# Latent attention: both heads of a tile as 64-row score products, with the former tile's values between scores and transposes

## The diff under test

Queries are kept once, with both heads in their natural rows, and the zeroed copies, the memsets and the per-tile fetch of queries go. A head's scores become products of 64 rows, one head in rows 0 to 63 and the other in rows 64 to 127, issued in turns. The unit becomes a tile with both heads; the loop is written out. TensorE's order becomes: scores of tile i+1, values of tile i-1, transposes of tile i. Scores have one buffer per head, exponentials and transposes two per head. The copy of the context transposes moves from VectorE to ScalarE, one for both heads. In the diff, the removed body of `latent_tokens`, is left out.

```diff
--- before.py
+++ after.py
@@ -1199,10 +1199,10 @@
 def latent_attention(nc, m, a):
     with ExitStack() as ctx:
         sb = lambda n, s: ctx.enter_context(nc.sbuf_tensor(f"lat_{n}", s, FP32))
-        kT = sb("kT", [DIM, BATCH + 1, L1_KEYS])
+        kT = sb("kT", [DIM, BATCH, L1_KEYS])
         v = sb("v", [PART, BATCH * 6, DIM])
-        qT = sb("qT", [DIM, (TILES + 2) * 2 * PART])
-        masked = sb("masked", [PART, ALLKEYS + KEYS])
+        qT = sb("qT", [DIM, TOKENS])
+        masked = sb("masked", [PART, ALLKEYS])
         latent_context(nc, m, a, kT, v, masked)
         latent_projections(nc, m, a, kT, v, qT, masked)
         latent_tokens(nc, m, kT, v, qT, masked)
@@ -1318,23 +1318,13 @@
         ss, rms, inv = sb("ss", [PART, 2, 16]), sb("rms", [PART, 2, 16]), sb("inv", [PART, 2, 16])
         ps_p = ctx.enter_context(nc.psum_tensor("latq_ps_p", [PART, 4, BLOCK], FP32))
         ps_t = ctx.enter_context(nc.psum_tensor("latq_ps_t", [PART, 2, BLOCK], FP32))
...
-        tiles = qT[:].rearrange("p (i h t) -> p i h t", h=2, t=PART)
         with nc.Block() as block:
             @block.sync
             def _(sp):
                 sp.dma_start(w[:], a["L1_xattn_WqkvT"]).then_inc(w_in, 16)
                 sp.wait_ge(w_in, 16)
-
-            @block.gpsimd
-            def _(pool):
-
-                for n, part in enumerate((kT[:, BATCH, :], masked[:, ALLKEYS:], tiles[64:128, :, 0, :], tiles[0:64, :, 1, :],
-                                          tiles[0:64, TILES:, 0, :], tiles[64:128, TILES:, 1, :])):
-                    if n:
-                        pool.wait_ge(zeroed, n)
-                    pool.memset(part, 0.0).then_inc(zeroed, 1)
 
             @block.tensor
             def _(pe):
@@ -1351,7 +1341,7 @@
                         mm.then_inc(p_ready, 1)
                     pe.wait_ge(normed, t + 1)
                     if t:
-                        pe.wait_ge(q_kept, 2 * t)
+                        pe.wait_ge(q_kept, t)
                     for j in range(4):
                         mm = pe.transpose(ps_t[:, 0, j * PART:(j + 1) * PART], qk[:, t % 2, j, 0:DIM], m.ident[:])
                     mm.then_inc(turned, 1)
@@ -1386,14 +1376,9 @@
                 step = lambda ins: (c.did(ins), c.wait())
                 step(dve.tensor_scalar(gain[:, 0:2, :], m.row("qn_g").unsqueeze(1).to_broadcast([PART, 2, L1_DH]), L1_DH ** -0.5, None, ALU.mult))
                 step(dve.tensor_copy(gain[:, 2:4, :], m.row("kn_g").unsqueeze(1).to_broadcast([PART, 2, L1_DH])))
-                dve.wait_ge(zeroed, 6)
-
                 def keep_queries(t):
                     dve.wait_ge(turned, 2 * t + 1)
-                    for h in range(2):
-                        part = slice(64 * h, 64 * h + 64)
-                        dve.tensor_copy(tiles[part, 4 * t:4 * t + 4, h, :],
-                                        ps_t[part, 0, :].rearrange("p (j t) -> p j t", j=4)).then_inc(q_kept, 1)
+                    dve.tensor_copy(qT[:, t * BLOCK:(t + 1) * BLOCK], ps_t[:, 0, :]).then_inc(q_kept, 1)
 
                 for t in range(BLOCKS):
                     dve.wait_ge(squares, t + 1)
@@ -1414,139 +1399,129 @@
 
 def latent_tokens(nc, m, kT, v, qT, masked):
 
...
     with ExitStack() as ctx:
         sb = lambda n, s: ctx.enter_context(nc.sbuf_tensor(f"lata_{n}", s, FP32))
         sem = lambda n: m.semaphore(nc, f"lata_{n}")
...
+        less, total, share = sb("less", [PART, 2, 2]), sb("total", [PART, 2, 2]), sb("share", [PART, 2, 2])
+        prob = sb("prob", [PART, 2, 2, L1_KEYS])
+        probT = sb("probT", [PART, 2, 2, 6, PART])
         ps_s = ctx.enter_context(nc.psum_tensor("lata_ps_s", [PART, 2, 2 * BLOCK], FP32))
         ps_a = ctx.enter_context(nc.psum_tensor("lata_ps_a", [PART, 2, BLOCK], FP32))
         ps_b = ctx.enter_context(nc.psum_tensor("lata_ps_b", [PART, BLOCK], FP32))
         ps_o = ctx.enter_context(nc.psum_tensor("lata_ps_o", [PART, BLOCK], FP32))
...
         CUT = [(c * PART, PART) for c in range(LAT_CHUNKS)] + [(SEQ, CTX_CHUNK), (SEQ + CTX_CHUNK, CTX_CHUNK)]
+        head = lambda h: slice(h * L1_DH, (h + 1) * L1_DH)
         with nc.Block() as block:
             @block.tensor
             def _(pe):
...
+                def scores(i):
+                    if i:
+                        pe.wait_ge(prob_ready, 2 * i)
+                    for at, count in ((0, SEQ), (SEQ, KEYS)):
+                        for h in range(2):
+                            mm = pe.matmul(ps_s[:, h, at:at + count], qT[head(h), i * PART:(i + 1) * PART],
+                                           kT[head(h), i // PER_BLOCK, at:at + count], start=True, stop=True)
+                            if at:
+                                mm.then_inc(s_ready, 1)
+
+                def turned(i):
+                    pe.wait_ge(prob_ready, 2 * i + 2)
+                    if i:
+                        pe.wait_ge(a_kept, 2 * i)
+                        pe.wait_ge(b_kept, i)
+                    for h in range(2):
+                        for c, (at, rows) in enumerate(CUT):
+                            out = ps_a[:, h, c * PART:(c + 1) * PART] if c < 4 else ps_b[0:rows, (2 * h + c - 4) * PART:(2 * h + c - 3) * PART]
+                            mm = pe.transpose(out, prob[:, i % 2, h, at:at + rows], m.ident[:])
                     mm.then_inc(t_ready, 1)
 
...
+                def weighted(i):
+                    pe.wait_ge(b_kept, i + 1)
+                    if i:
+                        pe.wait_ge(o_kept, 2 * i)
+                    for h in range(2):
+                        pe.wait_ge(a_kept, 2 * i + h + 1)
                         for c, (at, rows) in enumerate(CUT):
...
+                            mm = pe.matmul(ps_o[:, head(h)], probT[0:rows, i % 2, h, c, :], v[0:rows, i // PER_BLOCK * 6 + c, head(h)],
+                                           start=(c == 0), stop=(c == 5))
+                    mm.then_inc(pv_done, 1)
+
+                scores(0)
+                for i in range(TILES + 1):
+                    if i + 1 < TILES:
+                        scores(i + 1)
+                    if i:
+                        weighted(i - 1)
+                    if i < TILES:
+                        turned(i)
 
             @block.scalar
             def _(act):
...
+                def exponentials(i):
+                    if i >= 2:
+                        act.wait_ge(t_ready, i - 1)
+                        act.wait_ge(share_ready, i - 1)
+                    for h in range(2):
+                        act.wait_ge(less_ready, 2 * i + h + 1)
+                        nc.scalar.activation(prob[:, i % 2, h, :], ps_s[:, h, 0:L1_KEYS], ACT.Exp, bias=less[:, i % 2, h:h + 1],
+                                             accum_out=total[:, i % 2, h:h + 1]).then_inc(prob_ready, 1)
+
+                def keep_context(i):
+                    act.wait_ge(t_ready, i + 1)
+                    if i >= 2:
+                        act.wait_ge(pv_done, i - 1)
+                    nc.scalar.activation(probT[0:CTX_CHUNK, i % 2, :, 4:6, :], ps_b[0:CTX_CHUNK, :].rearrange("p (h c t) -> p h c t", h=2, c=2),
+                                         ACT.Copy).then_inc(b_kept, 1)
+
+                exponentials(0)
+                for i in range(TILES):
+                    keep_context(i)
+                    if i + 1 < TILES:
+                        exponentials(i + 1)
 
             @block.vector
             def _(dve):
...
+                def maxima(i):
+                    if i:
+                        dve.wait_ge(prob_ready, 2 * i)
+                    for h in range(2):
+                        n = 2 * i + h
+                        part = ps_s[:, h, SEQ:L1_KEYS]
+                        dve.wait_ge(s_ready, 2 * i + 2)
+                        dve.tensor_tensor(part, part, masked[:, i // PER_BLOCK * KEYS:(i // PER_BLOCK + 1) * KEYS], ALU.add).then_inc(mask_added, 1)
+                        dve.wait_ge(mask_added, n + 1)
+                        dve.tensor_reduce(less[:, i % 2, h:h + 1], ps_s[:, h, 0:L1_KEYS], AX.X, ALU.max, negate=True).then_inc(less_ready, 1)
+
+                def keep(i):
+                    dve.wait_ge(t_ready, i + 1)
+                    if i >= 2:
+                        dve.wait_ge(pv_done, i - 1)
+                    for h in range(2):
+                        dve.tensor_copy(probT[:, i % 2, h, 0:4, :], ps_a[:, h, :].rearrange("p (c t) -> p c t", c=4)).then_inc(a_kept, 1)
+
+                def over_sum(i):
+                    dve.wait_ge(prob_ready, 2 * i + 2)
+                    if i >= 2:
+                        dve.wait_ge(o_kept, 2 * i - 2)
+                    dve.reciprocal(share[:, i % 2, :], total[:, i % 2, :]).then_inc(share_ready, 1)
+
+                def keep_out(i):
+                    dve.wait_ge(pv_done, i + 1)
+                    dve.wait_ge(share_ready, i + 1)
+                    for h in range(2):
```

(57 more changed lines are left out.)

## What the kernel has to compute

```python
qn = rmsnorm(q, qn_g) * SCALE
kn = rmsnorm(k, kn_g)
attn = jnp.einsum('bhid,bhjd->bhij', qn, kn)
full_mask = jnp.pad(mask, ((0, 0), (0, m)), constant_values=True)
attn = jnp.where(full_mask[:, None, None, :], attn, -jnp.finfo(attn.dtype).max)
attn = jax.nn.softmax(attn, axis=-1)
out = jnp.einsum('bhij,bhjd->bhid', attn, v)
```

## The kernel as it stood

| What | Value |
|---|---|
| Time, median of 3 runs | 2049.74 us (2049.07 to 2050.72) |
| Profiled execution: time, span | 2054.8 us, 2053.0 us |
| `latent_tokens`, first score product to last division | 458.0 to 564.7 us |
| TensorE busy and granted clock, 470 to 550 us | 80.00 of 80.00 us, 1.00 |
| VectorE and ScalarE busy, 470 to 550 us | 64.35 and 23.57 of 80.00 us |
| Mask add; copy of 128x512; copy of 77x256; division of 128x64 | 326, 681, 409 and 280 ns |
| Copy of queries, 64x512 (8 of them) | 688 ns |
| Memsets on GpSimd in `latent_projections` | 6, 5.5 us in all |

### Its profile

How to read it: one execution, slowest core, us unless ns; L and a number is a source line. 1 busy time by engine, 2 the same in 40 slices (tenths; PEclk the granted TensorE clock), 3 DMA queues, 4 the chain that set the end, 5 groups by cost and what they waited for, 6 DMA issues and landing times. The chain is left out here.

```text
span 2053.0 us, 29911 instructions
## 1 busy us (share of the span) xinstructions
PE 1726.3 (84%) x9382; PEld 1325.4 (65%) x9382; DVE 1320.1 (64%) x3596; ACT 849.5 (41%) x2043; POOL 298.6 (15%) x297
## 2 busy tenths in 40 slices
PE   5277875359949999799995899999799999959998
PEld 2165654238836665488884566666599999946664
DVE  5977751657855663627776666765588888855553
ACT  3645553232224444445554333322433333345443
POOL 3275561010020000014445000000000000020000
PEclk8589888579979999999997999999899999979999
DMA  3000000000048789100004754751100000031111
GB/s 101 0 12 1 1 1 0 10 4 0 0 124 152 154 159 153 53 1 0 0 0 139 156 118 79 137 123 44 38 1 0 0 0 0 0 109 42 41 39 40
DMA packets 58243, 104.29 MB, mean 51 GB/s; under 512 B 9247, under 2 KB 13447, under 8 KB 58152
## 3 DMA queue, kind: packets, MB, share of 16 engines
q1 hardware_dynamic: 56872, 101.61, 22.2%
q10 hardware_dynamic: 1280, 1.59, 0.3%
HBM read 100.75 MB, written 2.42 MB: 50 GB/s over the span
## 5 line engine op out<-in xcount | busy, mean ns | idle before, releaser
L487 PE MATMUL L_ffn_ps_acc<-L_ffn_hidden,L_ffn_down 128*128 128x512 f32 x792 | 407.9, 599 | 19.9 <-ACT L_ffn_hidden L545 10.1
L261 PE MATMUL L_ffn_ps_h<-L_ffn_x_high,L_ffn_up_high 128*128 128x512 f32 x528 | 365.2, 692 | 0.0
L1084 ACT ACTIVATE L_xattn_prob<-L_xattn_ps_s,L_xattn_less 128x154 f32<-128x154 f32 (+1 forms) x394 | 200.0, 516 | 297.7 <-DVE L_xattn_share L1126 211.1
L1050 PE MATMUL L_xattn_ps_o<-L_xattn_values,L_xattn_probT 128*128 128x128 f32 (+3 forms) x1920 | 245.7, 275 | 0.0
L1050 PEld LDWEIGHTS L_xattn_ps_o<-L_xattn_values,L_xattn_probT 128*128 128x128 f32 (+1 forms) x1920 | 229.5, 192 | 0.0
L1114 DVE TENSOR_REDUCE L_xattn_less<-L_xattn_ps_s 128x1 f32<-128x616 f32 (+1 forms) x198 | 158.0, 798 | 95.2 <-PE L_xattn_ps_s L263 95.2
L262 PE MATMUL L_ffn_ps_h<-L_ffn_x_low,L_ffn_up_high 128*128 128x512 f32 x528 | 211.6, 401 | 0.0
L263 PE MATMUL L_ffn_ps_h<-L_ffn_x_high,L_ffn_up_low 128*128 128x512 f32 x528 | 210.8, 399 | 0.0
L487 PEld LDWEIGHTS L_ffn_ps_acc<-L_ffn_hidden,L_ffn_down 128*128 128x128 f32 x792 | 146.9, 191 | 60.2 <-issue 25.4
L261 PEld LDWEIGHTS L_ffn_ps_h<-L_ffn_x_high,L_ffn_up_high 128*128 128x128 f32 x528 | 102.0, 193 | 101.6 <-issue 84.1
L262 PEld LDWEIGHTS L_ffn_ps_h<-L_ffn_x_low,L_ffn_up_high 128*128 128x128 f32 x528 | 101.9, 193 | 98.3 <-issue 91.5
(11 more groups left out here) (434 smaller groups left out, 3253.8 us busy)
## 6 DMA issues: line engine op xcount, KB each, us to landing
L_ffn_share<-L_ffn_shares SPq DMA_DIRECT2D x128, 512.0 KB, 14.9
L_ffn_up<-L_ffn_ups SPq DMA_DIRECT2D x16, 512.0 KB, 6.1
L_ffn_share<-L_ffn_shares SPq DMA_DIRECT2D x32, 256.0 KB, 3.6
L_ffn_down<-L_ffn_downs SPq DMA_DIRECT2D x8, 512.0 KB, 8.3
L_ffn_down<-L_ffn_downs SPq DMA_DIRECT2D x8, 256.0 KB, 5.6
l_cos<-dft_cos SPq DMA_DIRECT2D x1, 1024.0 KB, 6.0
l_sin<-dft_sin SPq DMA_DIRECT2D x1, 1024.0 KB, 7.9
L_ffn_shares<-L_ffn_share_T ACTq DMA_DIRECT2D x8, 128.0 KB, 2.4
```

Of the source, the lines that this page charges most:

```text
L261: pe.matmul(out, w_high, x_high, start=True, stop=False)
L487: pe.matmul(ps_acc[:], down[:, c, :], hidden[:, n % HIDDEN, :], start=(c == 0), stop=(c == N - 1 and kind != "gelu")).then_inc(hid_used, 1)
L1050: mm = pe.matmul(ps_o[:, 0:DIM], probT[0:rows, k % 2, c, :], v, start=(G == 1 or u == 0) and c == 0, stop=(G == 1 or u == U - 1) and c == ...
L1084: ins = nc.scalar.activation(out, scores, ACT.Exp, bias=less[:, k % 2, g:g + 1], accum_out=total[:, k % 2, g:g + 1])
```

## Measured

Change in run time: +3.8%.

The changed kernel took 2127.83 us (2124.71 to 2129.5, 4 runs), against 2049.4 us before: ratio 1.038, 95% interval 1.0362 to 1.0398. It is 78.4 us slower, where 15 us faster had been forecast.

A forecast was written before the change was run, and what follows sets the result against it. It took TensorE to bound the kernel, with a wait loop as long as its period. About 15.5 us saved in tiles, 1.5 given back at the end and 1.5 gained in projections made about 15 us: 2034.5 us, between 2029 and 2042.

The forecast's parts named there:

- the loop of waits: Score-buffer loop per tile: VectorE copies, masks, maxima, last exponential and hops, 5.1 to 5.3 us, as long as TensorE's period.
- the clock of 1.00: TensorE around the change: never idle from 470 to 550 us and at the full clock.
- The named way to the slower side: Score halves run one behind the other: period stays 6.24 us, waits add 0.1 to 0.3 per tile, near 2052 us; chance 0.03.
- 5.25 us a tile: Tile of two heads in the stage: TensorE's period and wait loop about equally long, against 6.24 us before.
- about 15.5 us saved by that: Saving over the stage's 16 tiles, 1.0 us each.
- 1.5 given back at the end of the stage: Written-out end, where the last values wait for their copies: about 1.5 us lost.
- 1.5 gained in the projections: One copy of queries per block instead of two removes some 0.7 us four times, partly on the path: about 1.5 us.
- 1.25, 2.58 and 1.30: TensorE's period per tile: scores 1.25 us with halves at once (from 2.36), values 2.58, transposes 1.30; about 5.1 us.

## Afterwards

### Why the prediction was wrong

**The main cause.** The change put ScalarE's copy of the context transposes (the transposed exponentials of the context rows) ahead of the next tile's exponentials. The copy waits for the transposes, so the exponentials could not run beside the values, and TensorE idled about 2.3 us per tile; on that its granted clock fell from 1.00 to 0.54 (470 to 550 us). With that one line of order turned round, and everything else of the change kept, the kernel took 2040.16 us, ratio 0.9959 (0.9943 to 0.9975) to the kernel before, instead of 2127.83 us and 1.038.

**How the loss divides.** With three dummy products, whose output nothing uses, in the idle stretch from the fourth tile on, the late exponentials stayed and the clock returned to 1.00: ratio 1.0116. So of the 86 us between the changed kernel and the one with the copy moved back, about 54 us are the clock (1.038 less 1.0116, times 2049.4 us), and about 32 us the wait itself (1.0116 less 0.9959). The lengths of the stage say the same: 187.2 us in the changed kernel, 133.2 with the dummies, 98.0 with the copy behind the exponentials.

**The step that failed: the loop of waits.** The prediction summed it as copies on VectorE, masks and maxima, then the last exponential, with the next scores behind it, "5.1 to 5.3 us", and so let it run beside TensorE's values and transposes. ScalarE's context copy is no term of that sum, nor is its place ahead of the exponentials. The real loop is a single row: scores, values, transposes, context copy (0.59 us), two exponentials (0.8 each), next scores; about 7.8 us even at full clock (533.66 to 541.47 us with the dummies) and 11.8 us in a tile of the changed kernel (532.64 to 544.46). ScalarE was busy for only 13.09 of 80 us, yet its order set the time.

**What followed from it: the clock.** The prediction took over the clock of 1.00 from the kernel before, where TensorE was never idle from 470 to 550 us. Idle stretches of 2.27 us a tile were not in its sum, so neither was a slower TensorE. Values of two heads took 2.6 to 2.7 us at full clock and about 5.2 at half. The Trainium skill, "TensorE: Matmul & The Clock Gate" (Part 1: The HAM clock gate), says of this clock that "the default state is throttled, and activity releases the throttle"; the traces agree: 0.54 with the idle stretch, 0.96 over the same 470 to 550 us when dummies fill most of it.

**The named way to the slower side was another one, and did not happen.** It was that the 64-row halves would run one behind the other, with 2052 us; slower by over 0.2% had a chance of 0.03. They do run together: scores of a tile take 1.32 us, against 2.25 us at full height in the same order and at the same clock, 1.7 times as fast. The Trainium skill, "TensorE: Matmul & The Clock Gate" (Part 3: Packing small matmuls — row/col tiling), says that products in distinct row groups run at once; the trace agrees. Nor do the halves lower the clock by themselves: it was 1.00 with them once the copy was moved. But they share in the loss: with the idle stretch kept and the scores at full height (128-row products again, the other head's rows zero) the clock was 0.83 to 0.87 and the kernel took 2112.2 us, ratio 1.0297, some 17 us less than with the halves, although the score products are longer.

**Terms of the sum, with the order put right.** The sum had 5.25 us a tile, about 15.5 us saved by that, 1.5 given back at the end of the stage and 1.5 gained in the projections. With the copy behind the exponentials TensorE's own work sets the tile (69.87 of 70 us busy from 470 to 540 us): 1.32 us for scores, 2.73 for values and 1.41 for transposes, 5.46 in all, where the sum had 1.25, 2.58 and 1.30. Some 0.2 us of that come with the halves: with full-height scores in the same order, values and transposes took 2.62 and 1.32. So 16 x (6.24 - 5.46) gives 12.5 us. Outside the steady tiles the stage takes 98.0 - 16 x 5.46 = 10.6 us, against 106.7 - 16 x 6.24 = 6.9 before. That gives back 3.8 of the 12.5, so that the stage gains 8.7. The projections gained more than the 1.5 us forecast: from their first product to the first score it took 31.8 to 33.2 us in the three kernels with one copy of the queries, and 35.1 to 35.9 in the three with two. So the whole kernel with its copy moved gained about 8 us (ratio 0.9959), not 15.

### What to carry to other kernels

When work moves to a less busy engine, write down that engine's instructions in program order with what each waits for: an instruction placed early that waits for a late result holds back all behind it, however idle the engine is. Where TensorE bounds a stage, count an idle stretch in each turn of a loop at more than its length, because the clock may fall for the work that follows (here about 54 us on top of the wait's 32); a run with dummy products in the stretch separates the two. Put what feeds the bounding engine first, and copies that are needed a tile later behind it.

### What had not been expected of the hardware

With an idle stretch of only 2.27 us in each tile TensorE's clock was 0.53 to 0.65 for 170 us (470 to 640 us), though TensorE was busy for 82% of that time (138.88 of 170 us); with the stretch gone, or filled by dummy products, it was 1.00. With the same stretch before full-height scores it was 0.83 to 0.87: 0.58 in the scores right behind the stretch and 0.99 in the values and transposes that follow. Why the two kernels differ in this stays open. And adding useless work made a kernel faster: three dummy products per tile took the changed kernel from 2127.83 to 2072.13 us.
